# Two fused attention layers on one core: the next batch's first head placed among the output product

## What was changed

After the last head of a batch, six tiles of values come first, then the eight key tiles with stack 1 ahead of stack 0, and then the other seven tiles of values; the stores follow that order, and the two stacks have semaphores of their own. TensorE then projects the queries of the next batch's first head and puts its 16 maximum chunks between the products of the output, from the 14th on. VectorE splits those queries as soon as stack 1 is stored and the next context's low parts are made, and adds the output to the residual only after that head's maxima. The last batch stands outside of the loop on every engine and loads and splits no further context. In layer 1, batch 1's transposes and projections move from ahead of the units to among the first of them, and the wait for the feed-forward weights moves to their first use.

```diff
+V_FIRST = 6
+KV = [("v", n) for n in range(V_FIRST)] + [("k", n) for n in range(LOOP_TILES)] + [("v", n) for n in range(V_FIRST, KT)]
+KV_BANKS = (0, 1, 4, 5)
+FIRST_MAX = 12
...
-SELF_AT = {2: 0, 3: 12}
+SELF_AT = {1: -12, 2: 0, 3: 12}
+EARLY = {"a.t0": 0, "a.t1": 0, "a.q0": 1, "a.q1": 2, "a.k0": 3, "a.k1": 4, "a.v0": 6, "a.v1": 7}
...
+            def first_chunk(b, i):
+
+                q, c, use = i // 4, i % 4, 2 + i
+                if i == 0:
+                    pe.wait_ge(s["pads_ready"], 1)
+                    pe.wait_ge(s["ctx_hi"], b * 3 + 3)
+                    pe.wait_ge(s["ctx_mask"], b + 1)
+                    pe.wait_ge(s["w_free"], b * (H0 * W_HEAD) + 2)
...
+                for pos, (kind, n) in enumerate(KV):
+                    if pos >= 4:
+                        before, m = KV[pos - 4]
+                        if before == "v":
+                            pe.wait_ge(s["v_evac"], b * KT + m + 1)
+                        else:
+                            pe.wait_ge(s["k_r"], b * LOOP_TILES + m + 1)
...
+                pe.wait_ge(s["v_evac"], b * KT + KT)
+                if not last:
+                    first_project(b + 1)
                 pe.wait_ge(s["ut_done"], b * H0 + H0 + 1)
+                sent = 0
                 for q in range(QT):
                     for d in range(BC):
                         mm = pe.matmul(ps[:, 2 + q // 2, span(D * (q % 2), D)], ut[:, d, span(P * q, P)], wb[:, d, :],
                                        start=(d == 0), stop=(d == BC - 1))
+                        n = BC * q + d - FIRST_MAX
+                        if not last and n >= 0:
+                            goal = min(4 * QT, (n + 1) * 2 // 3)
+                            for i in range(sent, goal):
+                                first_chunk(b + 1, i)
+                            sent = max(sent, goal)
                 mm.then_inc(s["o0_done"], 1)
-                pe.wait_ge(s["k_r"], b * LOOP_TILES + LOOP_TILES)
+                if not last:
+                    for i in range(sent, 4 * QT):
+                        first_chunk(b + 1, i)
+                    first_rows(b + 1)
...
                 elif what == "c.g":
+                    if name == "c.g0":
+                        pe.wait_ge(s["w_back"], 32)
...
-            pe.wait_ge(s["w_back"], 32)
...
+                if not last:
+                    split_context_low(b + 1, rawA, rawB)
+                    dve.wait_ge(s["ky_stored"], b * ST_TILE + ST_TILE + 16)
+                    dve.wait_ge(s["k_lo"], b * LOOP_TILES + LOOP_TILES)
+                    settle(dve)
+                    first_head(b + 1)
                 dve.wait_ge(s["o0_done"], b + 1)
                 dve.wait_ge(s["x_loaded"], b * 16 + 16)
```

More of the change, by code:

```diff
@@ L93 @@
                     ("a.v0", 20), ("a.v1", 21)):
-        PLACE[b, name] = BEFORE if p is None else p + d
+        PLACE[b, name] = BEFORE if p is None else EARLY[name] if b == 1 else p + d
     p = CROSS_AT[b]
@@ L131 @@
 ST_TILE = 16 * 6
-KX_BATCH = 2 * ST_TILE
 def side_at(place):
@@ L268, in program @@
             w_full w_free m_ready qk_done exp_done pv_done u_done b_added p_split sum_mm rec_done b_moved ut_done o0_done
-            dve_head consts_stored w_parked v_mm v_evac kp_done k_hi k_r k_mid k_lo kx_stored vx_stored xr_ready xr_stored
+            dve_head consts_stored w_parked v_mm v_evac kp_done k_hi k_r k_mid k_lo kx_stored ky_stored vx_stored xr_ready xr_stored
             b_open xr_back0 xr_back1 xr_back2 xr_back3 w_back ones_ready dve_step pool_b
@@ L355, in load_l1_weights @@
                     sp.dma_start(rowc[:, i, :], t["rows"][i:i + 1, :].to_broadcast((P, D))).then_inc(s["consts_loaded"], 16)
-            prime(sp, "kx_stored", "vx_stored", "xr_stored")
+            prime(sp, "kx_stored", "ky_stored", "vx_stored", "xr_stored")
             load_pair(0, 0)
@@ L380, in _, with layer0_batch @@
             load_a(1)
-            def layer0_batch(b, first):
+            def layer0_batch(b, first, last):
                 for h in range(2, H0):
@@ L399, in layer0_batch, with store_values @@
                     sp.wait_ge(s["cn_ready"], 2)
[L401 to L418, removed]
+                if not last:
+                    sp.wait_ge(s["ctx_hi"], b * 3 + 3)
+                    settle(sp)
+                    sp.wait_ge(s["ctx_lo"], b * 2 + 2)
+                    settle(sp)
+                    sp.wait_ge(s["ctx_mask"], b + 1)
+                    settle(sp)
+                    sp.wait_ge(s["keys_ready"], b * 3 + 3)
+                    settle(sp)
+                    load_context(b + 1, rawA, rawB)
+                    load_keys(b + 1, cnS)
+                    sp.wait_ge(s["w_full"], b * (H0 * W_HEAD) + (H0 - 2) * W_HEAD + 2)
+                    settle(sp)
+                    load_a(0)
+                    sp.wait_ge(s["w_full"], b * (H0 * W_HEAD) + (H0 - 1) * W_HEAD + 2)
+                    settle(sp)
+                    load_xt(b + 1)
+                    load_a(1)
                 vdst = values_x[bass.ds(b, 1)].rearrange("b p k d -> (b p) k d")
-                for k0, kn in ((0, 7), (7, 6)):
+                def store_values(k0, kn):
                     sp.wait_ge(s["v_evac"], b * KT + k0 + kn)
@@ L424, in layer0_batch @@
                     sp.dma_start(vdst[:, span(k0, kn), :], vst[:, span(k0, kn), :]).then_inc(s["vx_stored"], 16)
-                for i in range(2):
-                    sp.wait_ge(s["k_lo"], b * LOOP_TILES + 4 * i + 4)
+                store_values(0, V_FIRST)
+                for i, stored in ((1, "ky_stored"), (0, "kx_stored")):
+                    sp.wait_ge(s["k_lo"], b * LOOP_TILES + 8 - 4 * i)
                     settle(sp)
@@ L431, in layer0_batch @@
                         for r in range(rn):
-                            sp.dma_start(dst[:, r0 + r], stk[i][:, s0 + r % sn, :]).then_inc(s["kx_stored"], 16)
+                            sp.dma_start(dst[:, r0 + r], stk[i][:, s0 + r % sn, :]).then_inc(s[stored], 16)
+                store_values(V_FIRST, KT - V_FIRST)
                 sp.wait_ge(s["xr_ready"], b + 1 + 1)
@@ L435, in layer0_batch @@
                 sp.dma_start(residual[bass.ds(b, 1)].rearrange("b p q d -> (b p) q d"), x0[:]).then_inc(s["xr_stored"], 16)
[L436 to L442, removed]
-            sp.wait_ge(s["o0_done"], NB)
[L445 to L449, removed]
+                if not last:
+                    sp.wait_ge(s["xr_stored"], b * 16 + 16 + 16)
+                    settle(sp)
+                    load_x(b + 1)
+            layer0_batch(0, True, False)
+            with sp.Fori(1, NB - 1) as b:
+                layer0_batch(b, False, False)
+            layer0_batch(NB - 1, False, True)
+            sp.wait_ge(s["o0_done"], NB)
+            sp.wait_ge(s["kx_stored"], NB * ST_TILE + 16)
+            sp.wait_ge(s["ky_stored"], NB * ST_TILE + 16)
             sp.wait_ge(s["vx_stored"], NB * 32 + 16)
@@ L452, in _ @@
             sp.wait_ge(s["consts_stored"], 16 * 4 * NB * NG)
[L453 to L456, removed]
             sp.sem_inc(s["b_open"], 1)
@@ L508, in _ @@
             load_key_heads(1, range(G))
-            for n in range(4, 8):
-                store_stack(SPLITS[n])
             load_queries(2)
@@ L672, in _ @@
             pool.sem_inc(s["cn_ready"], 1)
-            with pool.Fori(0, NB) as b:
+            with pool.Fori(0, NB - 1) as b:
                 pool.wait_ge(s["kp_done"], b * LOOP_TILES + LOOP_TILES)
@@ L721, in _ @@
                     for b, st in NORMS:
-                        if PLACE[b, st + ".t0"] == now:
+                        if PLACE[b, st + ".t0"] == now and (b, st) != (1, "a"):
                             add_bias(b, st)
@@ L755, in _, with first_project, first_rows, layer0_batch @@
             pe.wait_ge(s["ident_ready"], 1)
-            with pe.Fori(0, NB) as b:
+            def first_project(b):
+                pe.wait_ge(s["xt_loaded"], b * 16 + 16)
+                pe.wait_ge(s["a_loaded0"], b * (4 * 16) + 16)
+                for i in range(2):
+                    for k in range(2):
+                        mm = pe.matmul(bank(4 + i), abuf[0][:, k, span(P * i, P)], xT[:, k, :],
+                                       start=(k == 0), stop=(k == 1))
+                    mm.then_inc(s["w_full"], 1)
+            def first_chunk(b, i):
[5 more added lines that the diff above has]
+                    pe.wait_ge(s["w_free"], b * (H0 * W_HEAD) + 2)
+                if i == 1:
+                    pe.wait_ge(s["rec_done"], b * H0 + 1)
+                if use > 5:
+                    pe.wait_ge(s["w_free"], b * (H0 * W_HEAD) + use - 3)
+                o = bank(4 + use % 4, MC0)
+                pe.matmul(o, qa_hi[0][:, span(P * q, P)], cA_hi[:, span(MC0 * c, MC0)], start=True, stop=False)
+                pe.matmul(o, qmm[0][0:DB + 1, span(P * q, P)], cBm[0:DB + 1, span(MC0 * c, MC0)],
+                          start=False, stop=True).then_inc(s["w_full"], 1)
```

(207 more changed lines are left out.)

## The program it belongs to

```python
def _L0_xattn_ref(img_embed, sent_embed, atten_mask, Wq, Wk, Wv, Wo, gamma, beta):
    ...
    score = jnp.einsum('bhqd,bhkd->bhqk', Q, K) / math.sqrt(D)
    score = jnp.where(mask, score, -jnp.inf)
    attn = jax.nn.softmax(score, axis=-1)
    ctx = jnp.einsum('bhqk,bhkd->bqhd', attn, V).reshape(B, -1, H * D)
    out = ctx @ Wo + img_embed
    ...
def _L1_xattn_ref(x, context, ...):
    ...
    x = cross_attn(layernorm(x, ln1_g, ln1_b), layernorm(x, ln1_g, ln1_b), q1_w, k1_w, v1_w, o1_w, o1_b) + x
    x = cross_attn(layernorm(x, ln2_g, ln2_b), context, q2_w, k2_w, v2_w, o2_w, o2_b) + x
    x = geglu_ff(layernorm(x, ln3_g, ln3_b), ff1_w, ff1_b, ff2_w, ff2_b) + x
```

## The kernel as it stood

| what | value |
|---|---|
| median of three runs | 3004.63 us (2996.49 to 3005.21) |
| the profiled execution's own time | 2998.24 us |
| its span | 2996.5 us |
| TensorE busy | 2712.6 us, 91% |
| VectorE busy | 2084.7 us, 70% |
| ScalarE busy | 1293.1 us, 43% |
| granted clock of TensorE from 800 to 820 us, 820 to 840, 860 to 880, 880 to 900, 900 to 920 | 0.91, 1.00, 0.90, 0.50, 1.00 |
| TensorE busy in 1640 to 1680 us | 8.49 of 40 us |

### Its profile

One profiled execution on the slowest core, in us unless ns is written; L12 is line 12 of the kernel. 1 busy time (PEld: TensorE's weight loads), 2 busy tenths in 40 slices (PEclk: granted clock), 3 DMA queues, 4 the chain that ended last, 5 costly groups with the idle time before them and its releaser, 6 DMA issues.

```text
span 2996.5 us, 36756 instructions
## 1 busy us (share of the span) xinstructions
PE 2712.6 (91%) x12260; PEld 1646.2 (55%) x12260; DVE 2084.7 (70%) x3781; ACT 1293.1 (43%) x2307; POOL 359.0 (12%) x212
## 2 busy tenths in 40 slices
PE   4698998999989999899998378889999899899899
PEld 3576877787778777777777213333323233233225
DVE  3799875888757887578885477667677566566532
ACT  0132342333323333333333146664576656656661
POOL 2798002000020000200002100010100000000000
PEclk7899998999989999899999679998999999999999
DMA  8000303001030010200102333433232113212100
GB/s 257 8 14 7 138 11 113 4 7 40 11 109 8 7 40 11 110 8 7 40 11 98 113 110 102 113 90 76 59 84 70 40 32 73 43 32 70 31 10 20
DMA packets 129530, 167.00 MB, mean 56 GB/s; under 512 B 40006, under 2 KB 103307, under 8 KB 127568
## 3 DMA queue, kind: packets, MB, share of 16 engines
q1 hardware_dynamic: 128880, 164.68, 19.1%
q0 software_dynamic: 512, 0.53, 0.1%
HBM read 108.55 MB, written 60.56 MB: 56 GB/s over the span
## 4 chain that ended last, share of the span: by engine, by line
PE 76%; DVE 12%; SPq 3%; DMA 3%; issue 3%; ACT 2%; DVEq 0%; POOL 0%; ACTq 0%; POOLq 0%
PE ps L1026 8%; PE ps L1000 7%; PE ps L1042 6%; PE ps L917 5%; PE ps L783 3%; PE ps L784 3%; PE ps L812 3%; DVE nmp L1539 3%; PE ps L769 3%; PE ps L813 3%; PE ps L800 3%; PE ps L804 3%; PE ps L814 3%; PE ps L802 3%; PE ps L816 3%; PE ps L815 3%
## 5 line engine op out<-in xcount | busy, mean ns | idle before, releaser
L1221 ACT ACTIVATE pe<-ps 128x512 f32<-128x512 f32 x1088 | 583.4, 601 | 330.2 <-PE ps L1042 327.0
L1539 DVE TENSOR_REDUCE nmp<-ps 128x1 f32<-128x401 f32 x1024 | 510.3, 567 | 265.7 <-PE ps L1000 265.4
L1102 ACT ACTIVATE pt<-ps 128x512 f32<-128x512 f32 x416 | 248.7, 598 | 908.4 <-PE ps L804 846.6
L1000 PE MATMUL ps<-ks,qs 96*128 96x401 bf16 (+1 forms) x1280 | 423.2, 360 | 49.1 <-DVE nm L1539 19.0
L1042 PE MATMUL ps<-qs,ks 104*128 104x512 bf16 x1088 | 410.2, 390 | 47.1 <-ACT pe L1221 36.2
L1360 DVE TENSOR_TENSOR acc<-acc,pt 128x512 f32<-128x512 f32 x384 | 278.6, 726 | 198.2 <-ACT ph L1103 191.0
L1000 PEld LDWEIGHTS ps<-ks,qs 96*128 96x128 bf16 x1280 | 125.5, 98 | 352.0 <-DVE nmp L1539 199.0
L1362 DVE TENSOR_TENSOR pl<-pt,ph 128x512 fp32r<-128x512 f32 x416 | 300.7, 723 | 0.0
L1333 DVE TENSOR_REDUCE nmp<-ps 128x1 f32<-128x402 f32 x512 | 272.1, 568 | 9.6 <-PE ps L784 4.5
L1042 PEld LDWEIGHTS ps<-qs,ks 104*128 104x128 bf16 x1088 | 104.6, 98 | 276.4 <-ACT pe L1221 167.9
L1103 ACT ACTIVATE ph<-ps 128x512 fp32r<-128x512 f32 x416 | 246.7, 593 | 0.0
(11 more groups left out here) (215 smaller groups left out, 4223.5 us busy)
## 6 DMA issues: line engine op xcount, KB each, us to landing
ks<-stack_kx SPq DMA_DIRECT2D x64, 364.0 KB, 5.5
stack_kx<-stk SPq DMA_DIRECT2D x48, 416.0 KB
abuf<-scr_a SPq DMA_DIRECT2D x34, 256.0 KB, 2.6
rB<-rden_d SPq DMA_DIRECT2D x32, 256.0 KB, 4.5
ks<-stack_k SPq DMA_DIRECT2D x64, 112.0 KB, 2.3
vc<-values_x SPq DMA_DIRECT2D x16, 416.0 KB, 9.6
stack_q<-stg SPq DMA_DIRECT2D x48, 128.0 KB
stack_k<-stg SPq DMA_DIRECT2D x48, 128.0 KB
```

The costliest lines, as they stand in the source:

```text
L1000: pe.matmul(bank(CHUNK_BANKS[slot % CHUNK_DEPTH], kn), qs[0:MROW, u % QSLOTS, i, span(P * q, P)], ks[0:MROW, key_slot(u, i), span(k0, kn)] ...
L1221: sc.activation(pe1[:, n % 8, :], ps[:, SCORE_BANKS[n % SCORE_DEPTH], :], ACT.Exp, scale=DH1 ** -0.5) \
L1539: dve.tensor_reduce(dst, ps[:, o, 0:m], AX.X, ALU.max, negate=True).then_inc(s["c_free"], 1)
```

## Measured

Change in run time: -1.3%.

| kernel | median us | lowest to highest | ratio to before, 95% interval |
|---|---|---|---|
| before | 3001.58 | 2996.49 to 3005.21 (4 runs) | |
| after | 2961.02 | 2957.52 to 2964.20 (4 runs) | 0.9866, 0.9843 to 0.9889 |

The change makes the kernel 40.6 us faster by the medians. The profiled execution of after took 2964.20 us, the most of its four, and that of before 2998.24, so their spans, 2962.4 and 2996.5 us, differ by only 34.1.

What follows compares the result with a forecast made beforehand. The prediction took TensorE to be held up between batches by the stacks' stores. Boundaries, end of layer 0 and layer 1 summed as 27 + 4 + 14 = 45 us saved, giving 2958 us, range 2930 to 2984.

Steps and rivals of the forecast that it cites:

- The boundaries: Between two batches: about half of 16 to 18 us saved, 9 us at each of three boundaries, 27 in all.
- The key tiles' low part: At each boundary, the 4.50 us low part during GpSimd's mask stands ahead of values needing its bank: 3 to 4 us more.
- The clock: At each boundary TensorE stalls once or twice, and each stall may halve its clock for a while; no separate size.
- The end of layer 0: At layer 0's end the useless load (4.06 us with its issue, 4.4) disappears: 4 us in the sum.
- Layer 1: Layer 1's start: first unit 29 us sooner, batch 1's products return 12 to 15 us among the units, 14 us net.

## Looking back

### Why the prediction was right in its sum and wrong in a term

The measured outcome, 40.6 us faster, has one main cause and two smaller ones. The main one is the stretch between two batches: with layer 1 put back as it was, and only the boundaries and the end of layer 0 changed, the kernel took 2971.06 us, by its ratio 0.94% below the kernel before, of 1.34% for the whole change. From a batch's first values tile to the next batch's first scores the time fell from 62.6, 62.6 and 63.5 us to 57.3, 55.9 and 55.6, 19.9 us in all. The heads behind them are 4.9 us shorter in sum. The second cause is the wait for the feed-forward weights ahead of layer 1's first unit: that wait alone, put back, cost 8.4 us. The third is the useless load of x at layer 0's end; the stretch up to the read-back shrank by 4.3 us, and no run isolates the load.

- **The boundaries, forecast 9 us each, 27 in all.** Measured 19.9 up to the next scores, and 24.8 with the heads behind them. The forecast took about half off the 16 to 18 us that each boundary would have saved if nothing had waited, above all for the landing of stack 1. At the second boundary that is what happened: TensorE stood still for 6.17 us in the middle of the product, and the forecast, the 14th product at 25 us and the splits at 31, had made it about 6. That the store ends this wait was shown by storing stack 1 last again: the wait became 27.53 us and the kernel took 3027.72 us, slower than before the change. So the interleaving gains only together with the early store. At the first and third boundary something else ended the wait: stack 1 had landed at 478.53 and 1233.34, but VectorE was at the low parts of the next context until 481.08 and 1235.31, and only then split the queries. The forecast named the store alone, so that its time for the splits nearly fits there too is luck. No run made these low parts sooner.
- **The key tiles' low part, 3 to 4 us more per boundary.** The stall was there at two of three boundaries (3.70 and 3.68 us, 0 at the second), but it cost less than its length. Where it came, the later wait was 2.09 or 2.07 us and not 6.17, and the first chunk started 33.7 and 33.6 us behind the batch's first values tile, against 31.8 without the stall. The low part that is held belongs to stack 0, so the stall doesn't delay the store of stack 1 and uses up part of the wait behind it. The low part took 4.51 us for two at the second boundary, where one takes 0.57, while GpSimd was at its mask for 6.09 us. The Trainium skill, "SBUF — State Buffer", section "SBUF: two separate sides", says of VectorE with two inputs in SBUF, against a GpSimd instruction that reads SBUF, that whichever starts first has the shared ports for the whole instruction and the other is blocked. The trace agrees: the low part has both inputs in SBUF and was held until near the mask's end (846.44 against 847.02).
- **The clock, which each stall may halve for a while.** It did: the rate granted was 0.50 from 861 to 865 us behind the stall of 6.17 us, and from 466.6, within the stall of 3.70, to 473.2. But before the change the same place had a longer wait and a longer slow stretch behind it, so on balance the clock gave back time: at the second boundary the first five score products and the projection among them took 7.1 us before and 4.9 after.
- **The end of layer 0, where a load of the next x is left out, 4 us.** Measured 4.3.
- **Layer 1, 14 us net: the step that failed.** The forecast had the first unit 29 us sooner; counted from the read-back of the residuals it came 28.9 sooner. But it sized what returns among the units at 12 to 15 us, and it was 20.2. TensorE's busy time from the first unit to the cross keys' first load grew from 236.48 to 253.21 us, 16.7, and its idle time by 3.4. Net 8.7. With batch 1's front put back ahead of the units and the weights' wait left late, the kernel took 2962.70 us, as much as after: the first unit came 20.5 us later, and the units took 268.2 us again and not 288.3. The gain of layer 1 was the weights' wait alone (10.27 us of idle TensorE before; the 11.77 us of the forecast are the length of the DMA in the chain of waits), and moving batch 1's work into units where TensorE was already 88% busy (236.48 of 268.18 us) moved its cost with it.

The sum was off by 3 us (2958 against 2961.02), less than the 6.7 us between the lowest and the highest run; by the traces, the boundaries, the end of layer 0 and layer 1 gave 24.8, 4.3 and 8.7 us, 37.8 of the 45 forecast. Taken off the 3004.63 us known then, 45 us give 2959.6 and not 2958. The medians differ by more than the traces, 40.6 us, and that the total came so close is in part luck. A variant that puts the chunks 12 products later, to fill the stall, took 2966.18 us and gained nothing: the maxima and rows, which the last 12 products hide, then stand ahead of the scores, and at two of three boundaries some 3 us of idle time more.

### What to carry to other kernels

When work is pulled ahead of a long product, look for the landing that frees its buffers and count when it comes, in microseconds from a fixed event: with the store late the same interleaving cost 66.7 us (3027.72 against 2961.02). A stall that doesn't delay what ends a later wait uses up part of that wait, so the two don't add up in full. Where two things come close together, as the landing and the low parts do here with 2.0 and 2.6 us between them, look at each boundary for the one that ends the wait. Work moved from a serial front into a stretch where its engine is already near full brings its whole cost along, so move the wait that idles the engine first and measure it alone.

### What the runs showed of the hardware that was not expected

The length of TensorE's idle time did not set how long the low clock stayed. The windows of the kernel with stack 1 stored last, at its second boundary (stretch, then busy time of PE, PEld, DVE, ACT and POOL, then the granted clock, the DMA share and GB/s):

```profile
879.00:883.00 4.00, 0.00 (x0) 0.00 (x0) 0.00 (x0) 0.00 (x0) 0.00 (x0) 0.50 0.51 206
...
899.00:903.00 4.00, 2.69 (x7) 2.50 (x8) 1.92 (x5) 0.00 (x0) 0.00 (x0) 0.50 0.00 0
903.00:907.00 4.00, 4.00 (x19) 3.56 (x19) 1.97 (x4) 0.00 (x0) 0.00 (x0) 0.91 0.00 0
```

and of after, at the same place:

```profile
857.00:861.00 4.00, 0.00 (x0) 0.00 (x0) 3.80 (x7) 0.00 (x0) 0.97 (x1) 0.75 0.53 212
861.00:865.00 4.00, 3.70 (x10) 3.25 (x11) 1.40 (x3) 0.00 (x0) 0.00 (x0) 0.50 1.02 263
865.00:869.00 4.00, 4.00 (x19) 3.67 (x18) 1.75 (x4) 0.00 (x0) 0.00 (x0) 0.90 0.63 207
```

After 27.53 us of idle time TensorE resumed at 900.32 and had 0.91 in the window from 903; after 6.17 us it resumed at 861.30 and had 0.90 in the window from 865. In the kernel before, after 9.34 us, it resumed at 881.38 with the 16 chunks alone, then the rows and the first scores, and stayed at 0.50 until 896 and at 0.52 to 900. What decides between 4 and 19 us was not isolated.
